# A transformer layer on eight cores: feed-forward of two groups at once, with 512 moving columns

**Profile.** The page is one execution under the profiler, slowest core; times in us unless marked ns, Lnnn a source line. Parts: engine busy times, 40 slices in busy tenths (PEclk is TensorE's granted clock), DMA queues, the critical chain, the costliest instruction groups (busy, mean ns, idle before and its releaser), DMA issues.

```text
span 193.0 us, 3909 instructions; the slowest of 8 cores (190.6 to 193.0 us)
## 1 busy us (share of the span) xinstructions
PE 182.6 (95%) x1418; PEld 176.8 (92%) x1418; DVE 152.4 (79%) x325; ACT 110.5 (57%) x323; POOL 71.4 (37%) x80
## 2 busy tenths in 40 slices
PE   7789899999999999999999999999999999999970
PEld 6688799899899999989999999999999999999960
DVE  1285589998999897996789999898577895688744
ACT  3254489982894867980576576436447325665520
POOL 2000202030705555513008962343874562574600
PEclk9999999999999999999999999999999999999996
DMA  5877699879350323006002320234203200200211
GB/s 92 225 212 218 124 279 312 264 184 320 138 149 23 111 54 90 2 15 145 0 2 56 82 80 0 59 128 109 84 3 102 82 5 0 82 3 0 82 41 41
DMA packets 12147, 19.27 MB, mean 100 GB/s; under 512 B 1504, under 2 KB 9952, under 8 KB 12128
## 3 DMA queue, kind: packets, MB, share of 16 engines
q1 hardware_dynamic: 12128, 19.02, 35.7%
HBM read 13.77 MB, written 1.57 MB: 80 GB/s over the span
## 4 chain that ended last, share of the span: by engine, by line
PE 81%; DMA 10%; SPq 3%; ACT 3%; DVE 2%; issue 1%
PE psum L515 69%; DMA stage<-w_in 4%; DMA xT<-xT_in 4%; PE psum L638 4%; PE psum L612 3%; DMA qkT_last<-qkT 2%; PE psum L564 2%; PE psum L661 1%; PE psum L622 1%; SPq L431 1%; ACT qkT L737 1%; ACT w_hi L719 1%; DVE y L1044 0%; ACT y L828 0%; DVE bn L1048 0%
## 5 line engine op out<-in xcount | busy, mean ns | idle before, releaser
L515 PE MATMUL psum<-x1T_hi,w_hi 128*128 128x256 f32 x162 | 45.5, 281 | 0.0
L515 PE MATMUL psum<-x1T_hi,w_lo 128*128 128x256 f32 x162 | 45.3, 280 | 0.0
L515 PE MATMUL psum<-x1T_lo,w_hi 128*128 128x256 f32 x162 | 45.2, 279 | 0.0
L1130 POOL TENSOR_TENSOR hT_lo<-hT,hT_hi 128x256 fp32r<-128x256 f32 x36 | 28.9, 815 | 41.4 <-DVE hT_hi L1003 41.3
L791 ACT ACTIVATE half_z<-psum,cols_scaled 128x256 f32<-128x256 f32 x48 | 22.5, 470 | 18.3 <-POOL hT_lo L1130 10.9
L515 PE MATMUL psum<-w_hi,hT_hi 128*128 128x384 f32 x96 | 32.9, 342 | 0.0
L515 PE MATMUL psum<-w_hi,hT_lo 128*128 128x384 f32 x96 | 32.3, 336 | 0.0
L515 PE MATMUL psum<-w_lo,hT_hi 128*128 128x384 f32 x96 | 32.2, 336 | 0.0
L995 DVE SCALAR_TENSOR_TENSOR hT<-hT,half_z 128x256 f32<-128x256 f32 x48 | 24.4, 525 | 9.9 <-ACT hT L795 9.7
L743 ACT ACTIVATE probs<-probs,neg_max 128x128 f32<-128x128 f32 x64 | 24.9, 392 | 11.5 <-DVE neg_max L933 11.5
L515 PEld LDWEIGHTS psum<-x1T_hi,w_hi 128*128 128x128 f32 x162 | 30.4, 187 | 0.4 <-issue 0.2
(11 more groups left out here) (113 smaller groups left out, 385.7 us busy)
## 6 DMA issues: line engine op xcount, KB each, us to landing
stage<-w_in SPq DMA_DIRECT2D x6, 768.0 KB, 9.2
probsT<-probs SPq DMA_DIRECT2D x16, 128.0 KB, 2.7
stage<-watt_in SPq DMA_DIRECT2D x8, 192.0 KB, 5.9
x<-x_in SPq DMA_DIRECT2D x4, 384.0 KB, 4.2
x_gamma<-x_in SPq DMA_DIRECT2D x4, 384.0 KB, 3.5
out<-y SPq DMA_DIRECT2D x8, 192.0 KB, 1.9
xT<-xT_in SPq DMA_DIRECT2D x3, 384.0 KB, 5.4
rows<-rows_in SPq DMA_DIRECT2D x1, 960.0 KB, 12.4
```

Of the source, the lines that this page charges most:

```text
L515: done = nc.tensor.matmul(out, left[a](step), right[b](step), start=first and n == 0 and m == 0, stop=last and n == len(steps) - 1 and m == 2,
L1130: nc.gpsimd.tensor_tensor(hT_lo[:, f, :], hT[:, f % RING, :], plain(hT_hi[:, f, :]), ALU.subtract).then_inc(hT_lo_by_pool.sem, 1)
```

**Starting point.**

| | before |
|---|---|
| time, median of 3 runs | 194.69 us (193.78 to 195.26) |
| span of the profiled execution (slowest core) | 193.0 us |
| TensorE matmul busy | 182.6 us (95%) |
| VectorE busy | 152.4 us (79%) |
| ScalarE busy | 110.5 us (57%) |
| GpSimd busy | 71.4 us (37%) |
| TensorE's share of the chain that ended last | 81% |
| granted TensorE clock, both dies | 0.991 |

**Task.**

```python
scores = jnp.einsum('bhqd,bhkd->bhqk', q, k) * scaling + attn_bias[:, None, :, :]
ctx = jnp.einsum('bhij,bhjd->bhid', jax.nn.softmax(scores, axis=-1), v)
x1 = _rmsnorm(x + ctx.transpose(0, 2, 1, 3).reshape(b, n, d) @ wo + bo, alpha1, gamma1)
ff = jax.nn.silu(x1 @ w1 + b1) @ w2 + b2
x2 = _rmsnorm(x1 + ff, alpha2, gamma2)
out = _layernorm(x + x2, axis=-1)
```

**Patch.** Groups 0 and 1, and groups 2 and 3, go through the feed-forward as a pair: an up block has 512 moving columns, the four steps behind it work on 128x512, and the down product has four output tiles (`down0` to `down3`) in banks of their own. The hidden activations are kept for 6 blocks instead of 12. All remainders `hidden_lo` go to GpSimd. To make room, the input, the first-residual and the feed-forward operands share buffers: `moving_hi/lo` hold the split input and later the split `x1`, and `y2`, `x1_b2`, `x_gamma2` of a slot lie in `probs`, `qkT` and `v`. The orders of all five engines are new; among them, that of the transfers places the moves of heads and contexts elsewhere between the loads.

```diff
 GROUPS = 4
-LO_ON_POOL = (0, 1, 2, 3, 4, 5, 6, 7, 11)
+PAIRED = 2
+LO_ON_DVE = ()
 SYNC_ORDER = """
-    adj.0:0 wo.0:1 xT.1:0 wo.0:2 rows.0:0 heads.0:0-1 ident.0:0 xT.2:0 wo.0:0 w1.0:2 w2.0:1 w1.0:1 heads.1:0-1 w1.0:0
-    adj.1:0 x1.0:0 ctx.0:0-1 xT.3:0 w2.0:2 w2.0:0 rows.0:1 ctx.0:2-3 x_gamma2.0:0 adj.2:0 heads.2:0-1 ctx.1:0-1 x1.1:0
+    adj.0:0 xT.1:0 wo.0:0 heads.0:0-1 ident.0:0 rows.0:0 w1.0:2 x1.0:0 xT.2:0 heads.1:0-1 adj.1:0 wo.0:2 wo.0:1 w1.0:1
+    ctx.0:0-1 w1.0:0 xT.3:0 w2.0:2 ctx.0:2-3 heads.2:0 rows.0:1 heads.2:1 ctx.1:0-1 adj.2:0 x1.1:0 w2.0:0 ctx.1:2-3
 ...
 TENSOR_ORDER = """
-    scores.2:0-1@5,0,2,3 context.1:1@4 x1T.0:0-1@1,5 attention_out.1:0@0 up.0:0-11@1,5,7,6,1,5,7,4,6,1,5,2
-    attention_out.1:1@7 down.0:0@3 v.3:0@4 down.0:1 context.2:0@6 scores.3:0-1@0,7,1,5 down.0:2-5 down.0:6@2 down.0:7
+    context.1:1@4 scores.2:0@3,1 attention_out.1:0@2 v.2:0-1@6,3 x1T.0:0-1@1,4 scores.2:1@6,3 attention_out.1:1@5
+    qk.3:4-5@0,2 v.3:0-1@5,7 x1T.1:0-1@0,2 context.2:0@1 scores.3:0-1@6,4,0,2 up.0:0-5@3,1,3,1,3,1 context.2:1@3
+    down0.0:0@6 down1.0:0@4 attention_out.2:0@5 up.0:6@7 down0.0:1 down3.0:0@1 down3.0:1 up.0:7-8@3,7
 ...
+    down0.0:4 down2.0:4-5 down0.0:5 x1T.2:0-1@5,3 x1T.3:0-1@7,0 down3.0:4-5 up.1:0-5@5,3,7,0,6,4 down3.1:0@2 up.1:6@5
 ...
-        hT_hi = sb("hT_hi", [P, KF, NT], F32R)
-        hT_lo = sb("hT_lo", [P, KF, NT], F32R)
-        half_z = sb("half_z", [P, RING, NT])
-        hT = sb("hT", [P, RING, NT])
+        hT_hi = sb("hT_hi", [P, KEPT, PAIRED, NT], F32R)
+        hT_lo = sb("hT_lo", [P, KEPT, PAIRED, NT], F32R)
+        half_z = sb("half_z", [P, RING, PAIRED * NT])
+        hT = sb("hT", [P, RING, PAIRED * NT])
 ...
-            def ffn_up(g, f):
+            def ffn_up(p, f):
                 if f == 0:
-                    pe.wait_ge(x1T_split.sem, x1T_split.at(g, TILES))
+                    pe.wait_ge(x1T_split.sem, x1T_split.at(PAIRED * p + 1, TILES))
 ...
                 product(
-                    bank("up", g, f)[:, 0:NT],
+                    bank("up", p, f)[:, 0 : PAIRED * NT],
                     [lambda k, w=w: w[:, KD + k, tokens(f)] for w in (w_hi, w_lo)],
-                    [lambda k, a=a: a[:, k, :] for a in (x1T_hi, x1T_lo)],
+                    [lambda k, a=a: a[:, k, :, :].rearrange("p s n -> p (s n)") for a in (moving_hi, moving_lo)],
                     range(KD), True, True,
                 ).then_inc(up_done.sem, 1)
 ...
-            def ffn_down(g, n):
-                t, part = divmod(n, F2_PARTS)
+            def ffn_down(p, part, q):
+                half, t = divmod(q, TILES)
+                g = PAIRED * p + half
                 if part == 0:
-                    free_bank("down", g, t)
+                    free_bank("down", p, q)
                 blocks = (2 * part, 2 * part + 1)
 ...
-            def hidden_high(g, f):
-                if g > 0 and f == 0:
-                    dve.wait_ge(down_done.sem, down_done.at(g - 1, TILES))
+            def hidden_high(p, f):
+                held = p * KF + f - KEPT
+                if held >= 0 and held % 2 == 0:
+                    for q in range(QUADS):
+                        dve.wait_ge(down_part[q].sem, down_part[q].at(0, held // 2 + 1))
```

More of the change, by code:

```diff
@@ L61 @@
+    qk.3:3-5 x1T_hi.1:0-1 ctxT_hi.2:0 exp.2:4-7 silu.0:0-4 exp.3:0-3 ctxT_hi.2:1 silu.0:5-6 squares1.2:0 exp.3:4-7
+    silu.0:7 ctxT_hi.3:0 silu.0:8-11 ctxT_hi.3:1 squares1.2:1 squares1.3:0-1 x1T_hi.2:0-1 x1T_hi.3:0-1 squares2.0:0-1
+    squares2.1:0 silu.1:0-3 squares2.1:1 silu.1:4-7 last_hi.3:1 silu.1:8-11 table.3:0 squares2.2:0-1 squares2.3:0-1
+    root3.3:0-1
 """
 VECTOR_ORDER = """
-    xT_split.1:0 v.0:0 add_adj.0:0 max.0:0 add_adj.0:1 max.0:1 xT_split.2:0 norm.0:0-1 v.0:1 w_lo.0:2 add_adj.0:2
@@ L64 @@
[L64 to L68, removed]
@@ L79 @@
[L79 to L83, removed]
+    xT_split.1:0 w_hi.0:0 add_adj.0:0 max.0:0 add_adj.0:1 max.0:1 v.0:0-1 norm.0:0-1 add_adj.0:2-3 max.0:2-3 probsT.0:0
@@ new lines @@
+    xT_split.2:0 norm.0:2-3 ctxT_lo.0:0 w_lo.0:2 probsT.0:1 add_adj.1:0-1 max.1:0-1 w_lo.0:5 norm.1:0 v.1:0 norm.1:1
+    ctxT_lo.0:1 v.1:1 residual1.0:0 add_adj.1:2-3 max.1:2 probsT.1:0 xT_split.3:0 max.1:3 w_lo.0:4 norm.1:2-3 w_lo.0:3
+    ctxT_lo.1:0 probsT.1:1 residual1.0:1 w_lo.0:8 x1_scaled.0:0-1 add_adj.2:0 x1.0:0 max.2:0 add_adj.2:1 ctxT_lo.1:1
+    max.2:1 x1.0:1 v.2:0-1 norm.2:0-1 residual1.1:0 turn.2:0-1 residual1.1:1 w_lo.0:6 x1_scaled.1:0-1 x1.1:0 w_hi.0:7
+    x1.1:1 x1T_lo.0:0 add_adj.2:2 x1T_lo.0:1 x1T_lo.1:0-1 add_adj.2:3 max.2:2-3 ctxT_lo.2:0 norm.2:2-3 turn.2:2-3
@@ new lines @@
+    hidden.0:0-1 hidden_hi.0:0-1 hidden.0:2-3 hidden_hi.0:2-3 add_adj.3:0-1 max.3:0-1 v.3:0-1 norm.3:0-1 turn.3:0-1
+    residual1.2:0 ctxT_lo.2:1 hidden.0:4-5 hidden_hi.0:4-5 add_adj.3:2-3 max.3:2-3 norm.3:2 residual1.2:1 hidden.0:6
+    ctxT_lo.3:0 hidden_hi.0:6 hidden.0:7 norm.3:3 turn.3:2 hidden_hi.0:7 turn.3:3 hidden.0:8-9 hidden_hi.0:8-9
+    hidden.0:10 residual1.3:0 hidden.0:11 x1_scaled.2:0 ctxT_lo.3:1 hidden_hi.0:10-11 residual1.3:1 x1_scaled.2:1
+    x1_scaled.3:0-1 x1.2:0-1 x1.3:0-1 x1T_lo.2:0-1 x1T_lo.3:0-1 y2.0:0-1 y2.1:0-1 z.0:0 hidden.1:0-1 hidden_hi.1:0
@@ L84 @@
+    hidden.1:2 hidden_hi.1:1-2 z.0:1 hidden.1:3-4 hidden_hi.1:3 hidden.1:5 z.1:0-1 hidden_hi.1:4-5 hidden.1:6-7
+    hidden_hi.1:6 out.0:0 hidden_hi.1:7 hidden.1:8-9 out.0:1 last.3:1 out.1:0-1 hidden_hi.1:8-9 hidden.1:10-11
+    hidden_hi.1:10-11 y2.2:0-1 z.2:0-1 y2.3:0 out.2:0-1 z.3:0 y2.3:1 z.3:1 out.3:0-1
 """
 GPSIMD_ORDER = """
-    w_lo.0:1 w_lo.0:0 add_bo.0:0 w_lo.0:7 rstd1.0:0-1 x1_b2.0:0-1 add_gamma2.0:0 add_bo.1:0 hidden_lo.0:0-7
-    hidden_lo.0:11 rstd1.1:0-1 hidden_lo.1:0-1 rstd2.0:0 hidden_lo.1:2 rstd2.0:1 hidden_lo.1:3 x1_b2.1:0-1 rstd3.0:0-1
@@ L92 @@
+    rstd1.2:1 rstd1.3:0-1 rstd2.0:0-1 x1_b2.2:0 rstd2.1:0 hidden_lo.1:0-3 rstd3.0:0 rstd2.1:1 x1_b2.2:1 x1_b2.3:0-1
+    hidden_lo.1:4-7 rstd3.0:1 add_gamma2.2:0 rstd3.1:0-1 hidden_lo.1:8-11 add_gamma2.3:0 rstd2.2:0-1 rstd3.2:0-1
 """
@@ L121, in build @@
     RING = 3
+    KEPT = 6
+    QUADS = PAIRED * TILES
     PAIRS = KD
@@ L183, in build @@
         root = sb("root", [P, 2, TILES])
[L185 to L188, removed]
+        mean_square = sb("mean_square", [P, 2, QUADS])
+        rstd = sb("rstd", [P, 2, QUADS])
+        moments = sb("moments", [P, QUADS, 2])
+        rstd3 = sb("rstd3", [P, QUADS, 2])
         bn = sb("bn", [P, 6])
@@ L205, in build @@
         xT_in = signal("xT_in", 16)
-        x1_in = signal("x1_in", 16)
-        x_gamma2_in = signal("x_gamma2_in", 16)
+        x1_in = [signal(f"x1_in{s}", 16) for s in range(PAIRED)]
+        x_gamma2_in = [signal(f"x_gamma2_in{s}", 16) for s in range(PAIRED)]
         adj_in = signal("adj_in", 16)
@@ L210, in build @@
         context_moved = signal("context_moved", 16 * 2 * TILES)
-        out_stored = [signal(f"out_stored{t}", 16) for t in range(TILES)]
+        out_stored = [signal(f"out_stored{q}", 16) for q in range(QUADS)]
         PIECES = [(name, k) for name in ("qk", "v", "wo", "w1", "w2") for k in range(KD)]
@@ L232, in build @@
         up_done = signal("up_done", KF)
-        down_done = signal("down_done", TILES)
+        down_part = [signal(f"down_part{q}", F2_PARTS) for q in range(QUADS)]
         qk_evacuated = signal("qk_evacuated", QK)
@@ L277, in build @@
         out_ready = signal("out_ready", TILES)
-        hT_lo_by_pool = signal("hT_lo_by_pool", len(LO_ON_POOL))
-        x_gamma2_done = signal("x_gamma2_done")
+        hT_lo_by_pool = signal("hT_lo_by_pool", KF - len(LO_ON_DVE))
+        x_gamma2_done = [signal(f"x_gamma2_done{s}") for s in range(PAIRED)]
         x_bo_done = signal("x_bo_done")
@@ L296, in plain, with by_tile, kept, slot @@
             return ap.bitcast(F32)
-        def xT_parts(g):
-            return (x1T_hi, x1T_lo) if g == 1 else (xT_hi, xT_lo)
+        xT = xT_or_x1[:, 0 : KD * NT].rearrange("p (k n) -> p k n", k=KD)
+        qkT_flat = [qkT[:, slot, :, :].rearrange("p c n -> p (c n)") for slot in range(2)]
+        def by_tile(ap):
+            return ap.rearrange("p (t d) -> p t d", t=TILES)
+        x1s = [x1[:, :, :], by_tile(xT_or_x1[:, :])]
+        x1_b2s = [x1_b2[:, :, :], by_tile(qkT_flat[0][:, 0 : TILES * D])]
+        x_gamma2s = [by_tile(v[:, :, :, :].rearrange("p t h d -> p (t h d)")[:, 0 : TILES * D]), by_tile(qkT_flat[0][:, TILES * D : 2 * TILES * D])]
+        y2s = [by_tile(probs[:, :, :].rearrange("p h n -> p (h n)")[:, 0 : TILES * (D + 1)]), by_tile(qkT_flat[1][:, 0 : TILES * (D + 1)])]
+        def kept(a, f):
+            return a[:, f % KEPT, :, :].rearrange("p s n -> p (s n)")
+        def slot(g):
+            return g % PAIRED
+        def quad(g, t):
+            return slot(g) * TILES + t
+        def down_done(g, t):
+            sem = down_part[quad(g, t)]
+            return sem.sem, sem.at(g // PAIRED, F2_PARTS)
         LAST = (G - 1, TILES - 1)
-        flat_hi, flat_lo = (a[:, :, :].rearrange("p k n -> p (k n)") for a in (xT_hi, xT_lo))
```

(99 more changed lines are left out.)

215 lines of the change are left out of this document (101 added, 114 removed).

**Effect.** New time over old: 1.0267, so slower.

| | before | after |
|---|---|---|
| median time, same comparison | 194.97 us | 200.7 us |
| ratio after to before, 95% interval | | 1.0267 (1.0232 to 1.0303) |
| span of the profiled execution (slowest core) | 193.0 us | 199.3 us |
| spans of its eight cores | 190.6 to 193.0 us | 193.6 to 199.3 us |
| TensorE matmul busy | 182.6 us (95%) | 186.3 us (93%) |

The changed kernel was forecast 1.7 us faster and is slower. Over the other three the changed kernel stands at 200.2 us, 5.2 us above the 194.97 us of the kernel before.

A forecast was written before the change was run, and what follows sets the result against it. TensorE was taken to bound the kernel where the change acts. 194.7 - 1.5 (matmul overhead) - 1.0 (head waits) + 0.5 (stall) + 0.3 (tail) = 193.0 us, range 189.8 to 197.5.

The forecast's parts named there:

- TensorE sets the time from 50 to 187 us: Where the change acts, TensorE is busy almost without a gap and weight loads hide under matmuls; VectorE is the nearest rival.
- 216 pairs of 256-column matmuls become one of 512: Up products: one 512-column start replaces two of 256, so matmul overhead of 0.6 to 2.4 us goes; 1.5 taken.
- The upper part of the band: Up products: 0.224 us per 512-column start if all above one column a cycle is constant; saving up to 2.4 us.
- Off the path: The 512-wide steps of the other engines also save fixed costs, off the path; no size given.
- The reordered transfers take away the waits for moved heads: TensorE's two queues: reordered issues can remove waits of 0.8 and 1.2 us, partly the same time; 1.0 us taken.
- The fillers look about long enough; I allow 0.5 us of stall.: Before the first feed-forward: some 8 us of TensorE work moves ahead, with about as much VectorE work; 0.5 us added.
- The count: Of the orders: some 8 us of TensorE work moves ahead of the first feed-forward, with about as much VectorE work.
- The tail grows by 0.3 us: At the end: four output tiles instead of two finish close together, with VectorE working after the last matmul; 0.3 us added.
- The strongest way to the other side: Before the first paired up-projection: saturated VectorE leaves TensorE idle 4 us, about 197 us; slower by over 1% given 0.28.

**Why the prediction was wrong: a longer attention front, in which TensorE waits.**

The main cause of the slowdown is the pairing. The changed kernel's four executions have the median 200.7 us and the three that are compared 200.2 us, against 194.97 us, so 5.2 us are to be explained. The first up block now needs groups 0 and 1 both through attention. So 8.1 us of TensorE's attention work moved ahead of it, and no feed-forward work is left to put between the steps of that attention. When the first up block starts, TensorE is 15.8 us behind its own work (its start less the undisturbed time of all matmuls before it, mean of eight cores), against 10.6 us before. That is 5.2 us, and nothing later gives it back (5.5 us at 160 us of work). The rest of the account: 0.8 us less matmul work, 0.3 us more lost behind that point, 0.5 us more tail, together the 5.2 us by which the mean core's span grew in the profiled executions (191.5 to 196.7 us). The slowest core's span grew by 6.3 us there, since the cores spread over 5.7 us instead of 2.4.

What shows that it is the pairing: with the pairing kept and the engines' orders put back as they were up to group 0's transposes, the kernel took 208.3 us. It lost no more than the kernel before up to that point, and 12.8 us in the 8 us of work that pairing puts behind it: TensorE stood still there for moved contexts and for the tile to transpose of group 1, and for moved probabilities of group 2, 6.9 to 8.3 us on each core, and ran at a lower clock behind these waits. The changed kernel's own orders lose little in that stretch (0.7 us): they ask for the results of attention earlier, and pay before it, 4.5 of the 5.2 us by 53 us of work. What it waits for up to the first up block is mostly VectorE, 3.4 us against 0.5 in the kernel before, and moved contexts, 1.0 us against none. The longest single wait, 1.9 us for group 1's contexts, stands on the slowest core only. That each paired order must lose this much is not shown: two were tried, and the new front without the pairing was not run.

Point by point:

- *TensorE sets the time from 50 to 187 us.* True of the kernel before. In the changed one, on its slowest core, its share of the chain that ended last fell from 81% to 52%, with 18% on VectorE and 14% on transfers.
- *216 pairs of 256-column matmuls become one of 512, which saves 1.5 us (0.6 to 2.4).* The mechanism held and the size was off. A start with 512 columns took 0.232 us, exactly the line through the two narrower widths, so 0.6 to 0.9 us instead of 1.5. The kernel with the up products cut back to 256 columns took 200.8 us against 200.2, a difference of the right size but within its scatter (199.3 to 202.1). The upper part of the band rested on 0.224 us a start, from the guess that all above one column a cycle is a constant; the 0.232 us measured say that it is not. Off the path, the 512-wide product on VectorE saved nothing (1074 ns against two of 525), the `half_z` step on ScalarE did (688 ns against two of 470).
- *The reordered transfers take away the waits for moved heads, 1.0 us.* The term was read from the slowest core. On the matmul queue only three of the eight cores had such waits, 0.2 us in the mean of all, and two still have them (0.4 and 0.2 us). And waits for moved contexts, 0.4 to 2.8 us in total, came on all eight cores, where no core had one before. With three of the transfers' placements turned back, the time was 200.0 us against 200.2, no different.
- *"The fillers look about long enough; I allow 0.5 us of stall."* This is the step that failed: 5.2 us. The count compared amounts, so much VectorE work under so much TensorE work, and not the order in which results come. TensorE asked for split inputs, for `v` out of PSUM and for moved contexts before they were there, with VectorE busy 8.7 to 9.9 us of every ten from 30 to 70 us. With the old order of the front, contexts, the tile to transpose and moved probabilities each came late, 7.1 us on one core, while VectorE was busy only 5.28 and 6.31 us in ten: there it was the chain of steps and not the amount of work.
- *The tail grows by 0.3 us.* 0.5 us, from 6.5 to 7.0. Two tiles are normalised on VectorE behind the last matmul, where it was one.
- *The strongest way to the other side: VectorE, full before the first up block, leaves TensorE idle 4 us, about 197 us.* The place and nearly the size were right, and most of the new waits are for VectorE's results, 2.9 us more than before. That it is the amount of VectorE's work was only a part. With four weight remainders made for 16 of 1536 columns, so that VectorE had less to do, the changed kernel's cores went from 196.1 to 194.7 us (medians of their spans), 1.4 of 5.1 us, and the same relief did nothing in the kernel before (191.0 and 191.15 us). The other 3.7 us remain, with VectorE busy 5.0 to 7.6 us from 50 to 60 us but full again behind it.

What stays open: how those 3.7 us divide among VectorE's remaining load, the order of its steps and the context moves, and by how much a better order of the paired front could bring them down. None of these was tried. The 1.4 us compare cores on two chips, and single executions with the relief spread from 193.7 to 196.15 us.

**What to carry to other kernels.**

When two units of work are fused, ask first what the bounding engine will do during the serial chain of the second: write down the independent work that stands between its steps now, and see if it is still there. Read waits on all cores and not on the slowest one, as its longest wait may be its own. Compare chains in their order, not sums of busy time, and count how far the bounding engine is behind its own work at a few points; that number showed the loss at once, where busy shares (95% and 93%) hardly did. A saving of 0.004 us on a pair of matmuls of 0.236 us is not worth an 8 us longer front.

**What the runs showed of the hardware.**

Moving work from VectorE to GpSimd made VectorE slower. With four weight remainders on GpSimd the kernel took 205.1 us instead of 200.2, and a VectorE operation with all its operands in SBUF took 3.82 us instead of 0.61 us, ending 0.42 us after a GpSimd subtraction of 3.47 us begun just before it. A VectorE add with one input in PSUM, beside the next GpSimd operation, kept its 0.68 us. The changed kernel shows the same by itself, in the timeline of GpSimd and VectorE on core 0:

```profile
64.41 1.81 POOL L1148 TENSOR_TENSOR xT_or_x<-xT_or_x,rows 128x768 f32<-128x768 f32 x1 [6.06 <-DMA xT_or_x<-x_in]
...
64.53 2.22 DVE L977 TENSOR_TENSOR probs<-probs,inv_sum 128x512 f32<-128x512 f32 x1
...
66.88 0.69 DVE L977 TENSOR_TENSOR probs<-probs,inv_sum 128x512 f32<-128x512 f32 x1
```

One softmax normalisation takes 2.22 us beside the GpSimd add, the next 0.69 us after it. By the Trainium skill, "SBUF — State Buffer", section "Who interferes with whom", a VectorE instruction with two SBUF inputs contends with a GpSimd instruction that reads SBUF, and the one that comes second waits for the whole of the other. The traces agree. The page "Perfetto Trace Analysis" of the Trainium skill, section "Optimizing Scalar/DVE Operations", warns that offloading between these two might not help; here the kernel with the work moved took 4.9 us more, lower granted clock behind the longer waits included.

GpSimd took 3.47 us for a subtraction of 1536 columns that VectorE does in 1.75 us.

Granted clock: on core 0 of the changed kernel, behind the wait of 1.9 us at 65.7 to 67.6 us, starts with 256 columns were 0.21 us apart until about 72 us and 0.12 us after that, the two levels of 1.2 and 2.4 GHz. So that wait cost more than its length: ten starts from 69.87 to 72.00 us took 2.13 us instead of 1.18, 1.0 us more on that core. The other seven cores kept the full clock there. In the kernel with the old order of the front and 7.1 us of such waits the mean granted clock of core 7 from 70 to 80 us was 0.67.
